# Layer 1's expert rows: four loads issued at once, and the statistics of the next norm taken behind each add

**Profile.** How to read it: one execution, slowest core, us unless ns; L and a number is a source line. 1 busy time by engine, 2 the same in 40 slices (tenths; PEclk the granted TensorE clock), 3 DMA queues, 4 the chain that set the end, 5 groups by cost and what they waited for, 6 DMA issues and landing times. The chain is left out here.

```text
span 3498.5 us, 77906 instructions
## 1 busy us (share of the span) xinstructions
PE 2926.0 (84%) x23239; PEld 2004.9 (57%) x23239; DVE 2498.6 (71%) x7699; ACT 2017.0 (58%) x6248; POOL 1886.9 (54%) x1994
## 2 busy tenths in 40 slices
PE   7999698899998988679999978888772779869967
PEld 5769544567776876446777743333341447736645
DVE  7976767889997762448999958989876124457863
ACT  5545504789997553127888854545430225569954
POOL 4640202678886981445767748888840531127830
PEclk9999899999999999789999998999885889979989
DMA  3210002422221000221111123444330239800000
GB/s 110 87 40 0 7 1 72 132 82 86 86 87 51 1 7 20 72 64 33 36 38 37 37 74 132 141 136 141 134 141 3 35 68 241 198 8 1 2 7 24
DMA packets 142313, 233.86 MB, mean 67 GB/s; under 512 B 28652, under 2 KB 104718, under 8 KB 141431
## 3 DMA queue, kind: packets, MB, share of 16 engines
q1 hardware_dynamic: 133944, 221.59, 21.4%
q0 software_dynamic: 8128, 9.45, 1.5%
HBM read 200.42 MB, written 13.71 MB: 61 GB/s over the span
## 5 line engine op out<-in xcount | busy, mean ns | idle before, releaser
L3479 PE MATMUL l2a_pY<-l2a_hc,ident 128*128 128x512 f32 x512 | 275.3, 677 | 89.7 <-POOL l2a_hc L3398 55.5
L2705 POOL TENSOR_TENSOR l2x_att_prob<-l2x_att_prob,l2x_att_rs 128x1024 f32<-128x1024 f32 x128 | 242.3, 1893 | 134.6 <-DVE l2x_att_rs L2926 134.6
L3368 POOL TENSOR_TENSOR l2a_dbu<-l2a_dx,l2a_BC 128x1024 f32<-128x1024 f32 x128 | 298.6, 2354 | 21.2 <-PE l2a_pY L3479 10.6
L2876 ACT ACTIVATE l2x_att_prob<-l2x_att_prob,l2x_att_nmx 128x257 f32<-128x257 f32 x512 | 255.1, 500 | 81.0 <-DVE l2x_att_nmx L2921 80.9
L2705 POOL TENSOR_TENSOR l1x_att_prob<-l1x_att_prob,l1x_att_rs 128x1024 f32<-128x1024 f32 x128 | 242.3, 1893 | 76.1 <-DVE l1x_att_rs L2926 76.1
L3496 ACT ACTIVATE l2a_pA<-l2a_dl,l2a_A 128x512 f32<-128x512 f32 x256 | 174.5, 689 | 187.8 <-DVE l2a_pH L3602 112.1
L2876 ACT ACTIVATE l1x_att_prob<-l1x_att_prob,l1x_att_nmx 128x257 f32<-128x257 f32 x512 | 255.4, 502 | 25.9 <-DVE l1x_att_nmx L2921 23.1
L3479 PEld LDWEIGHTS l2a_pY<-l2a_hc,ident 128*128 128x128 f32 x512 | 103.6, 211 | 253.0 <-issue 120.4
L3602 DVE TENSOR_TENSOR_SCAN l2a_pH<-l2a_pA,l2a_dbu 128x512 f32<-128x512 f32 x192 | 224.8, 1216 | 23.2 <-POOL l2a_dbu L3368 12.2
L2921 DVE CUSTOM_DVE_ANT_0 l1x_att_prob<-l1x_att_pS,l1x_att_mask 128x257 f32<-128x257 f32 x512 | 192.4, 414 | 7.5 <-PE l1x_att_pS L2793 7.2
L2921 DVE CUSTOM_DVE_ANT_0 l2x_att_prob<-l2x_att_pS,l2x_att_mask 128x257 f32<-128x257 f32 x512 | 191.4, 412 | 3.4 <-PE l2x_att_pS L2793 3.0
(11 more groups left out here) (763 smaller groups left out, 8866.8 us busy)
## 6 DMA issues: line engine op xcount, KB each, us to landing
l2a_BC<-l2a_rows SPq DMA_DIRECT2D x128, 512.0 KB, 3.8
l3x_att_ctn<-ctx_n SPq DMA_DIRECT2D x32, 576.0 KB, 13.7
l0x_att_kvs<-ctx_t SPq DMA_DIRECT2D x32, 514.0 KB, 3.5
l1x_att_ctx<-ctx_t SPq DMA_DIRECT2D x128, 128.5 KB, 2.1
l1x_k_xin<-ctx_t SPq DMA_DIRECT2D x32, 514.0 KB, 3.5
l1x_att_kT<-l1x_KA SPq DMA_DIRECT2D x128, 128.5 KB, 2.2
l2x_att_ctx<-ctx_t SPq DMA_DIRECT2D x128, 128.5 KB, 2.1
l3x_att_ctx<-ctx_t SPq DMA_DIRECT2D x32, 514.0 KB, 11.8
```

Source lines behind the costliest of these rows:

```text
L2705: pool.tensor_tensor(p, p, bc(rs[:, b, :], 2, LAST), ALU.mult).then_inc(scaled, 1)
L2876: last = act.activation(prob[:, b, j, 0:KEYS], prob[:, b, j, 0:KEYS], ACT.Exp, bias=nmx[:, b, j:j + 1], scale=-1.0, accum_out=sums[:, b, j ...
L3368: pool.tensor_tensor(dbu[:, u % 3], dx[:, g % 2], bc(BC[:, u % RING, 0, :], 1, NC), ALU.mult).then_inc(dbu_made, 1)
L3479: last = pe.matmul(pY[c][:, :], env.ident[:, :], hc[:, u % 3, c, :], start=False, stop=n == NS - 1)
```

**Timings so far.**

- median of 3 runs: 3499.23 us
- the profiled execution, its time: 3500.63 us
- the profiled execution, its span: 3498.5 us
- granted TensorE clock, mean: 0.919
- PE busy: 2926.0 us (84%)
- DVE busy: 2498.6 us (71%)
- ACT busy: 2017.0 us (58%)
- POOL busy: 1886.9 us (54%)

**Task.**

```python
def _layernorm(x, axis=-1, eps=1e-05):
    m = jnp.mean(x, axis=axis, keepdims=True)
    v = jnp.var(x, axis=axis, keepdims=True)
    return (x - m) / jnp.sqrt(v + eps)
...
    x = x + _L1_ffn_ref(_layernorm(x, axis=-1), L1_ffn_Wr, ...)     # one of 8 experts for each row
    x = x + _L2_xattn_ref(_layernorm(x, axis=-1), ctx_1024, ctx_1024, ...)
```

**Patch.** The four loads are issued back to back, each with a semaphore of its own. Behind each add VectorE takes the statistics of the 8 tiles of the part and joins them into `env.mv`. The norm that follows is `normalise_measured`, without `bn_stats` and `bn_aggr`, in place of `normalise`. The waits of the add, the statistics and the join are on semaphores that VectorE itself raises.

```diff
+        returned = [st.sem(f"returned{k}") for k in range(PARTS)]
...
                 for k in range(PARTS):
                     sp.dma_start(back[:, k * PER:(k + 1) * PER, :], rows[:, k * PER:(k + 1) * PER, :]
-                                 ).then_inc(returned, 16)
-                    sp.wait_ge(returned, 16 * (k + 1))
-                    sp.sem_inc(added, 1)
+                                 ).then_inc(returned[k], 16)
...
                 for k in range(PARTS):
+                    dve.wait_ge(returned[k], 16)
+                    tiles = range(k * PER, (k + 1) * PER)
+                    x = env.X[:, k * PER:(k + 1) * PER, :]
+                    dve.tensor_tensor(x, x, back[:, k * PER:(k + 1) * PER, :], ALU.add).then_inc(added, 1)
                     dve.wait_ge(added, k + 1)
-                    x = env.X[:, k * PER:(k + 1) * PER, :]
-                    dve.tensor_tensor(x, x, back[:, k * PER:(k + 1) * PER, :], ALU.add)
+                    for n in tiles:
+                        last = measure(dve, env, env.X, n)
+                    last.then_inc(measured, 1)
+                    dve.wait_ge(measured, k + 1)
+                    for n in tiles:
+                        join(dve, env, n)
...
 def l2_xattn(nc, env, a):
     def projected(early):
         def norm(own):
-            normalise(nc, env, "l2x_ln", env.X, dst_t=env.XNT, early=own + early)
+            normalise_measured(nc, env, "l2x_ln", env.X, env.XNT, early=own + early)
```

More of the change, by code:

```diff
@@ L1109, in top_experts @@
         landed, stored = env.top_landed, env.top_stored
-        turned, x_kept, h_made, h_kept, u_made, u_kept, y_made, y_kept, returned, added = (st.sem(n) for n in (
-            "turned", "x_kept", "h_made", "h_kept", "u_made", "u_kept", "y_made", "y_kept", "returned", "added"))
+        turned, x_kept, h_made, h_kept, u_made, u_kept, y_made, y_kept, added, measured = (st.sem(n) for n in (
+            "turned", "x_kept", "h_made", "h_kept", "u_made", "u_kept", "y_made", "y_kept", "added", "measured"))
         PARTS = 4
         PER = TILES // PARTS
+        returned = [st.sem(f"returned{k}") for k in range(PARTS)]
         def done(eng, sem, n):
```

**After the run.** The kernel needs nearly the same time, 0.25% less.

| | before | after |
|---|---|---|
| median, 20 runs each | 3498.24 us | 3486.18 us |
| lowest to highest | 3484.75 to 3507.21 | 3481.38 to 3497.06 |
| the profiled execution, its time | 3500.63 us | 3482.84 us |
| the profiled execution, its span | 3498.5 us | 3481.0 us |

The ratio of the two kernels' runs is 0.9975 with a 95% interval from 0.9965 to 0.9985, so about 8.7 us faster (5.2 to 12.2). The two medians lie 12.1 us apart and the two means 9.3; the ratio and its interval are what this document goes by. The 20 runs of the kernel before lie up to 22 us apart; the three runs that stood ahead of the prediction lay 0.2 us apart.

A forecast was written before the change was run, and what follows sets the result against it. The prediction took a serial chain (fourth add, then norm) to bound the kernel where the change acts: expert stage 1.6 us longer, norm 5.6 shorter, together -4.0 us, so 3495.2 us, range 3493.0 to 3497.4.

The forecast's parts named there:

- The loads land in a row and VectorE sets the pace: Expert stage: loads issued together land about 1.4 us apart; VectorE then sets the pace at about 3.6 us a part.
- the expert stage 1.4 to 1.7 us longer: Expert stage: four parts on VectorE end at 1567.8 to 1568.1 instead of 1566.4, 1.4 to 1.7 us later.
- The norm that begins with its statistics is 4.8 to 6.2 us shorter: Norm behind the expert stage: from 15.5 us to between 9.3 and 10.7, giving back 4.8 to 6.2 us.
- The projection behind it keeps its own length: Projection behind the norm: claimed to keep its own length, with no term in the sum.
- the 4.0 that was summed: Sum for the chain: 1.6 us lost in the expert stage less 5.6 gained in the norm, -4.0 us.
- a way in which the change could lose: Loads land together, VectorE ends 5.5 us later, norm saves 4.8, colder TensorE clock in the projection costs another microsecond: 3500.9 us.
- the statistics fill the 8 us that the loads save: Expert stage: issuing loads together saves 8 us or so of waiting, and 9 us of statistics fill it.
- 1 chance in 20: Whole kernel: faster by over 0.2%, 7.0 us, more than the sum has room for; chance 0.05.

**Why the prediction was wrong.**

**The forecast was a gain of 4.0 us, with a range from 3493.0 to 3497.4 us; the median came to 3486.18 us, and by the ratio 0.9975 (0.9965 to 0.9985) the gain is 8.7 us, 5.2 at least.** The main cause of the gain is the shorter chain from the read-back of the expert rows to the attention's first matmul: 43.6 and 43.4 us in two profiles of the kernel before, 37.5 and 38.1 us in two of the changed kernel, so 5.4 to 6.1 us less. The norm gives 5.1 to 5.4 of it and the projection behind it 1.7; the expert stage takes 1.0 to 1.4 back. The chain's 5.4 to 6.1 lie inside the interval of the gain (5.2 to 12.2). Of the 4.7 us by which the gain exceeds the forecast, the projection is 1.7; the rest isn't assigned to any step.

**The loads land in a row and VectorE sets the pace: right.** All four had landed 8.2 us after the first issue, the last VectorE operation ended 18.1 us after it. The forecast had the expert stage 1.4 to 1.7 us longer; it was 1.0 us in the first pair of profiles and 1.4 in the second, with 3.5 us for a part instead of 3.6.

**The norm that begins with its statistics is 4.8 to 6.2 us shorter: right.** From its start to the projection's first matmul it went from 15.9 to 10.5 us (15.9 to 10.8 in the second pair). It lost 8.8 us of VectorE work (6.44 of statistics, 2.40 of joins) and became only 5.4 shorter. By the timelines the old norm ran part of that work beside ScalarE, GpSimd and TensorE, and its table load (1.28 us) beside the first statistics; now the table load and the root stand alone ahead of everything, with VectorE idle for 1.9 us.

**"The projection behind it keeps its own length": wrong, and the step of the sum that failed.** It went from 10.3 to 8.6 us. In both profiles of the kernel before the granted clock fell to 0.50 for 3.4 us at its start, after 3.41 us in which TensorE was busy for 1.49 and 1.48, with a pause of 1.5 us among them; in both of the changed kernel it stayed at 1.00. With filling matmuls put between the turns of the old norm, and nothing else edited, the clock stayed at 1.00 and the chain took 41.8 instead of 43.4 to 43.6 us, in one profile. The granted clock was 0.50 through the last 17 us of the old expert stage, in which TensorE did nothing, and rose to 1.00 within the norm's filling matmuls, 6.1 and 2.8 us after the first of them. What makes it fall at the projection is not settled: in two profiles with the same norm and projection, but with the four loads issued at once, it didn't. So the 1.7 us is measured, and that the change of the norm brings it isn't shown. Without it the chain gained 3.7 to 4.4 us, which is about the 4.0 that was summed. The forecast looked at the clock only for a way in which the change could lose.

**The sum of the parts hid what each was worth.** With the four loads issued at once and nothing else, the chain took 33.9 us in two profiles; with the statistics and the measured norm alone it took 38.5 us; with both 37.5 and 38.1. With the projection at 8.6 us everywhere, the loads alone gain 7.8 to 8.0 us, the statistics alone 3.2 to 3.3, both together 3.7 to 4.4. Before, VectorE idled 2.7 us between two adds, and statistics put there were nearly free: with them the expert stage grew by 2.0 us only. The loads at once remove just that idle time. Then the statistics are 9.0 us or more on the path for the 5.1 to 5.4 that the norm saves. The forecast said that the statistics fill the 8 us that the loads save, but took this for the price of the gain in the norm, and didn't see that the smaller change is the faster one in this stretch. For the stretch the profiles show it. For the whole kernel it isn't shown: the ratios to the kernel before, 0.9978 with the loads alone and 0.9976 with the whole change, can't tell the two apart.

**The range was too narrow for totals that scatter like these.** The median lies 6.8 us below its lower end. The three runs known to the forecast lay 0.2 us apart, and its range has no term for scatter; twenty runs of the same kernel went from 3484.75 to 3507.21 us, with a median 1.0 us below that of the three. Outside the chain two profiles of the kernel before differ by 13 us and two of the kernel with the loads alone by 16, so that 11.4 of the 17.5 us between the first two profiles need no cause in the change. The 2.6 to 3.3 us between the ratio's 8.7 and the chain's 5.4 to 6.1 lie within its interval and can't be assigned; the runs don't separate scatter from an effect of the change on other stages. Whether the kernel is faster by more than 0.2% stays open as well, since the interval goes from 0.15% to 0.35%; the forecast gave that 1 chance in 20, which was too little.

**What to carry to other kernels.**

When a change removes an engine's waits and gives the same engine new work to fill them, price each half alone: the two gains share one idle time, and here the half with the loads was worth about 8 us of the stretch and both together 3.7 to 4.4, with the clock's part left out. The four loads issued at once overlap mostly with one another here: 9.1 against 17.1 us for the stage with bare adds. And for a change worth less than the spread of the whole program, compare the touched stretch in two profiles of each kernel, and take the spread of the totals from many runs, never from three that happen to agree.

**What the runs showed that was not expected.**

- A clock fall at a short stage behind a norm cost 1.7 us: eight products of 128x512 float32 took 8.80 us instead of 7.11, though the granted clock had been 1.00 for 10.2 us ahead of the fall (13.7 in the second profile). It came in two of two profiles of the kernel before and in none of two of the kernel with the same norm and projection and the four loads issued at once; in the second of these the clock fell later, from 1583.1 to 1586.6 us, where the stretch was already over. What decides between the two was not found.
- Four loads of 512 KB issued at once landed within 8.2 us of the first issue, where four in a row took about 15.8; the first of them landed at most 0.5 us later than one that was alone in flight (4.1 and 4.4 us in the two profiles of the changed kernel, 3.9 and 4.0 in the two with the loads alone, against 3.9).
- Two executions of one kernel differ by 13 or 16 us outside the touched stretch, at a mean granted clock between 0.919 and 0.925. Between the first and the last score matmul of one untouched attention stage lie 7 us of the 13 (163.7 and 156.9) and 9 of the 16 (163.0 and 171.9).
